# A two-layer graph network on one core: edge counts taken on half arrays, and the self part of the mixing moved to the start

## The chip, the cores and the metric

One core of a Trainium2 chip runs the kernel alone. The metric is the device time of one execution in microseconds (us). Three executions of the kernel before gave 2156.8, 2161.28 and 2163.81; the median, 2161.28, is the time before.

## The reference: what is computed

There are N = 6250 nodes with 128 features and E = 106250 directed edges, sorted by destination (every node has a loop edge, and every random edge is there in both directions).

```python
h = relu(layernorm(x))
msg = ew * (h[dst] @ W_i + h[src] @ W_j + ea @ W_e)     # first convolution
x1 = x + segment_sum(msg, dst) + h @ W_self
h1 = relu(layernorm(x1))
h2 = relu(mean_over_edges(h1[src]) @ W1_l.T + b1 + h1 @ W1_r.T)
h3 = mean_over_edges(h2[src]) @ W2_l.T + b2 + h2 @ W2_r.T
out = x1 + log_softmax(h3)
```

Per destination node the first convolution needs the weighted sum of h over its sources, the weighted sum of the edge attributes, and the sum of the weights (which multiplies `h @ W_i`). `h @ [W_self | W_i]` does not depend on the edges; it is called the self part here.

## The kernel before

The nodes are 49 blocks of 128. Edges are 831 tiles of 128, read in 70 groups of 12 tiles (1536 edges).

**The counts.** The second and third convolution use a matrix of edge counts between nodes, 49 x 49 blocks. Because the edges are sorted, four consecutive destination nodes share a window of at most 128 edges. For a window, `hot` (lines 1215 to 1242) builds on VectorE two one-hot arrays: `Rt` (128 edges x 128, the source's place in its block) and `Jt` (128 edges x 196, the source's block (49) times the place of the destination in the window (4)). One TensorE matmul, `Rt` loaded as weights and `Jt` streamed, gives the counts of the window. `hot` makes eight windows (an oct) at a time; `count` (lines 1244 to 1286) multiplies them in two parts of four windows each into two banks of PSUM (`pc`), and ScalarE copies the part (784 values per partition) out. 38 blocks are plain: their counts go as uint8 to `Cb` and by DMA to `c_d`. 13 blocks (BM = 36 and up) are also weighted: for the first convolution their aggregation is done with a weighted count matrix `Mt` rather than by gathering rows. The weight is split in three bf16 parts, multiplied into `Rt` and `RW` (line 1236), and each window takes three matmuls (lines 1261 to 1263). `weigh` (line 1305) then multiplies `Mt` with all 49 blocks of `H`, which stays in SBUF.

**Gathered groups.** For blocks below BM, `load_group` has GpSimd gather twelve times 128 rows of h from DRAM (`Dt<-h_d`, line 879), one indirect DMA after the other, into one of three buffers; `level1` (line 904) sums a group by destination with fp32 matmuls of 32 weight columns each, on four column tiles; `block_sum` (line 995) puts a block together. NGP = 52 groups are treated so. The last 20 groups (`load_q`, `level1_q`, line 948) need only edge attributes, no gather.

**A block of the first convolution.** `block_flip` (line 1029) transposes the two sums and the block of `H`, `block_mix` (lines 1057 to 1060) multiplies with the weights, among them 256 columns of the self part, and VectorE adds (lines 1066, 1074). Then come `block_norm`, `give` and `give_r` (line 1176, line 1183).

**The order.** Each engine has one queue in order. The program writes tasks with a tick number; `LAG` shifts one engine's share of a task; the tasks are sorted by tick. Eight ticks make a group. The count parts are spread over groups 1 to NGP-6 in proportion to weights (WM for a weighted part); extra work (Dq groups, weigh) comes in every EVERY ticks; a block's stages follow each other by GAPS. A wait for a semaphore of another engine holds everything behind it in that engine's queue.

**The dense stage.** After the counts the two layers of count-matrix products run (`dense`, line 1461, `cast`, lines 1394 and 1396, `take`, line 1477), with the gathers for the last eleven blocks (line 1500) beside them.

**The start.** `common_*` loads x into `H`, checks the shape of the edge list, normalises `H` in place, stores it to `h_d`, and fetches the windows' edges (`positions`, lines 480 to 490). `windows`, `flip_tables` and `node_counts` turn them into the tables `keyT` and `remT`.

## Time and profile before

| | |
|---|---|
| median of 3 executions | 2161.28 us |
| the profiled execution's own time | 2159.82 us |
| its span in the trace | 2157.9 us |
| TensorE matmul busy | 1399.0 us (65%) |
| VectorE busy | 1047.0 us (49%) |
| ScalarE busy | 794.4 us (37%) |
| GpSimd busy | 1002.4 us (46%) |

Busy times are sums over the span, in one profiled execution; idle time is the remainder. A group of instructions has one line of the kernel, one engine and one shape; matmuls are pipelined, so the mean of one is longer than the distance from one to the next. An fp32 matmul stands as two records.

### The profile page before, as it was taken

The numbers are of one execution on the slowest core, as the hardware profiler recorded it, in microseconds if no ns is written. First come the engines' busy times: TensorE is split into PE (matmuls) and PEld (weight loads), VectorE is DVE, ScalarE is ACT, GpSimd is POOL, SyncE is SP. The second block draws the span as 40 slices with busy tenths as digits, with TensorE's granted clock in tenths as the row PEclk, the third lists the DMA queues.
The fourth block names the chain that finished last, engine by engine and source line by source line (L and its number), as shares of the span: only waits on it lengthen the run. The fifth ranks groups of instructions, "written<-read, shape, count | busy, mean of one in ns | idle before, by whom it ended". The sixth has DMA issues, their size and how long they took to land. (4 is left out here: it accounts for less than half of the span.)

```text
span 2157.9 us, 27393 instructions
## 1 busy us (share of the span) xinstructions
PE 1399.0 (65%) x9615; PEld 1101.6 (51%) x9615; DVE 1047.0 (49%) x2057; ACT 794.4 (37%) x1230; POOL 1002.4 (46%) x1044
## 2 busy tenths in 40 slices
PE   0246667566665567667565655956787768777786
PEld 0135556455455456456454333745565546565555
DVE  6744545545454545455453553543344335445555
ACT  4122333323333333333333443533343334444445
POOL 4754443443434444444434455145555523555652
PEclk9988887778778788787887677988898888879999
DMA  7344433433333333333323446544454445455553
GB/s 233 94 114 137 128 87 95 133 97 97 118 93 110 103 100 113 113 102 95 107 72 107 137 125 189 139 123 132 128 157 124 134 124 162 119 148 154 137 163 104
DMA packets 320638, 266.99 MB, mean 124 GB/s; under 512 B 32329, under 2 KB 298084, under 8 KB 320500
## 3 DMA queue, kind: packets, MB, share of 16 engines
q1 hardware_dynamic: 272836, 189.44, 29.8%
q0 software_dynamic: 33552, 69.34, 12.4%
q10 hardware_dynamic: 14112, 6.43, 1.0%
q8 instruction: 79, 1.29, 0.2%
q14 instruction: 59, 0.48, 0.1%
HBM read 212.08 MB, written 53.00 MB: 123 GB/s over the span
## 5 line engine op out<-in xcount | busy, mean ns | idle before, releaser
L879 POOL DMA_INDIRECT Dt<-h_d,idx x624 | 607.4, 973 | 710.9 <-PE ps L904 519.6
L1500 POOL DMA_INDIRECT Dg<-g_d,idx x390 | 370.1, 949 | 393.6 <-PE ps L1535 181.2
L1461 PE MATMUL pc<-Kt,hi 128*128 128x512 f32 (+1 forms) x980 | 420.9, 432 | 54.9 <-issue 28.6
L1461 PE MATMUL pc<-Kt,lo 128*128 128x512 f32 (+1 forms) x980 | 400.0, 411 | 1.2 <-issue 1.1
L1277 ACT ACTIVATE Cb<-pc 128x784 uint8<-128x784 f32 x304 | 242.6, 823 | 257.6 <-remote 169.7
L1265 PE MATMUL pc<-Jt,Rt 128*128 128x196 bf16 x1216 | 172.9, 278 | 246.6 <-ACT Cb L1277 112.4
L1396 ACT ACTIVATE Kt<-Ut 128x2048 fp32r<-128x2048 uint8 (+1 forms) x140 | 254.0, 1820 | 147.9 <-PE pc L1461 63.7
L1394 DVE CAST Kt<-Ut 128x1536 fp32r<-128x1536 uint8 (+1 forms) x140 | 229.3, 1641 | 81.0 <-PE pc L1461 47.8
L1265 PEld LDWEIGHTS pc<-Jt,Rt 128*128 128x128 bf16 x1216 | 112.7, 107 | 299.8 <-issue 275.8
L1461 PEld LDWEIGHTS pc<-Kt,hi 128*128 128x128 f32 x980 | 205.4, 210 | 106.6 <-issue 47.8
L1461 PEld LDWEIGHTS pc<-Kt,lo 128*128 128x128 f32 x980 | 203.8, 208 | 38.4 <-issue 2.5
L1305 PE MATMUL ps<-Mt,H 128*128 128x128 f32 x1274 | 197.2, 315 | 27.0 <-issue 26.1
L1239 DVE TENSOR_TENSOR Jt<-ps,keyT 128x1568 bf16<-128x1568 bf16 x204 | 196.4, 968 | 26.1 <-remote 18.5
L1305 PEld LDWEIGHTS ps<-Mt,H 128*128 128x128 f32 x1274 | 185.1, 228 | 35.1 <-issue 34.0
L1277 ACT ACTIVATE Mt<-pc 128x784 f32<-128x784 f32 x104 | 85.2, 823 | 256.7 <-PE pc L1263 170.7
L1183 DVE TENSOR_TENSOR rt<-ps,bia 128x128 f32<-128x128 f32 x98 | 28.5, 291 | 273.8 <-remote 133.1
L1225 DVE TENSOR_TENSOR Rt<-ps,remT 128x2048 bf16<-128x2048 bf16 x102 | 123.9, 1215 | 75.3 <-remote 59.0
L1261 PE MATMUL pc<-Jt,Rt 128*128 128x196 bf16 x416 | 112.9, 271 | 24.7 <-ACT Mt L1277 20.9
L904 PE MATMUL ps<-Dt,Sw 128*32 128x257 f32 x1248 | 98.6, 458 | 33.6 <-issue 13.5
L1263 PE MATMUL pc<-Jt,RW 128*128 128x196 bf16 x416 | 111.9, 269 | 2.6 <-issue 2.6
L1262 PE MATMUL pc<-Jt,RW 128*128 128x196 bf16 x416 | 112.1, 269 | 0.4 <-issue 0.4
L995 PE MATMUL ps<-Pt,OH 128*128 128x257 f32 x252 | 76.5, 452 | 49.9 <-issue 27.5
(162 smaller groups left out, 1629.6 us busy)
## 6 DMA issues: line engine op xcount, KB each, us to landing
Ut<-c_d SPq DMA_DIRECT2D x126, 448.0 KB
Dt<-in_ea SPq DMA_DIRECT2D x208, 192.0 KB
c_d<-Cb SPq DMA_DIRECT2D x38, 784.0 KB
Dq<-in_ea SPq DMA_DIRECT2D x77, 192.0 KB
Dt<-h_d,idx POOLq DMA_INDIRECT x624
g_d<-ht ACTq DMA_DIRECT2D x98, 64.0 KB
r_d<-rt SPq DMA_DIRECT2D x98, 64.0 KB
sp<-g_d SPq DMA_DIRECT2D x14, 448.0 KB
```

Source lines behind the costliest of these rows:

```text
L879: e.indirect_dma_start(Dt[:, s, t, 0:128], None, h_d, bass.IndirectOffsetOnAxis(idx[:, c:c + 1], 0))\
L1225: link(e, e.tensor_tensor(pairs(R), every(ip[:, 0:128], 16), each(remT[:, 8 * k:8 * k + 16, :], 64), ALU.is_equal))
L1239: e.tensor_tensor(pairs(Jt[:, i % NJ, :, :]), every(ip, 8), each(keyT[:, 8 * k:8 * k + 8, :], 98), ALU.is_equal).then_inc(s_jr, 1)
L1261: e.matmul(dst, own, J, start=True, stop=False)
L1262: e.matmul(dst, RW[:, m % 2, 0, w, :], J, start=False, stop=False)
L1265: last = e.matmul(dst, own, J, start=True, stop=True)
L1277: e.activation(dst.rearrange("p q (w d) -> p w q d", d=4), src.rearrange("p w (q d) -> p w q d", d=4), ACT.Copy).then_inc(s_ce, 1)
L1305: last = e.matmul(ps[2][:, 0:128], H[:, q, :], Mt[:, q, :], start=(q == 0), stop=(q == NB - 1))
L1394: e.tensor_copy(dst, src).then_inc(s_kv, 1)
L1396: e.activation(dst, src, ACT.Copy).then_inc(s_ka, 1)
L1461: last = e.matmul(pc[:, k % AHEAD, 0:n], part[:, q, :], Kt[:, t % NK, j - q0, 0:n], start=(x == 0 and t % 2 == 0 and j == 0 and part is hi ...
L1500: e.indirect_dma_start(Dg[:, s, t, :], None, (g1_d, g2_d)[L], bass.IndirectOffsetOnAxis(idx[:, c:c + 1], 0)).then_inc(s_gg[s], 16)
```

## The change

Six things are changed together.

1. A window of at most 128 edges for four nodes becomes two half windows of at most 64 edges for two nodes each, in the upper and the lower 64 partitions of the same array. `Jt` has 98 columns instead of 196. Each window takes two matmuls of 64 rows and 98 columns instead of one of 128 rows and 196 columns; the halves go to different banks. The order of columns in `Cb`, `Mt` changes, and `take` and `block_flip` put it back (`in_order`).
2. The three weight parts are multiplied into `Jt` and `JW` (128 x 784) rather than into `Rt` and `RW` (128 x 1024).
3. The self part, `H @ [W_self | W_i]` with x added by an identity matmul, is computed for all blocks at the start (`self_flip`, `self_mix`), stored as `hw_d` (256 columns) and read back by `block_sum` in place of x. `block_flip` and `block_mix` lose the part of `H`. x stays in an array `X` of its own.
4. BM goes from 36 to 34: 15 weighted blocks. NGP becomes 49 instead of 52, and 23 instead of 20 groups are loaded without a gather; the plain blocks stay 38.
5. `level1` uses bank 1 of PSUM and not bank 0; there are four `Jt` and three `Rt` instead of three and two.
6. WM, EVERY, GAPS and LAG have other values; node counts are taken over 64 columns.

```diff
-BM = 36
+BM = 34
-GAPS = (5, 5, 6, 4, 4, 6)
-EVERY = 3
+GAPS = (5, 5, 8, 4, 4, 6)
+EVERY = 2
-WM = 1.5
+WM = 2.2
-    "block_sum.dve": -6, "hot.dve": -2, "block_norm.dve": -3, "count.act": 1,
-    "give.act": -1, "block_mix.act": 3, "load_q.dve": 3, "block_mix.dve": 1,
+    "block_sum.dve": -6, "hot.dve": -2, "block_norm.dve": -1, "count.act": 1,
+    "give.act": -1, "block_mix.act": 4, "load_q.dve": 3, "block_mix.dve": 3, "give_r.dve": 2,
-NJ = 3
-NR = 2
+NJ = 4
+NR = 3
...
-            here = rows[:, :, :].bitcast(F32)
+            here = rows[:, :, 0:64].bitcast(F32)
             for j in range(4):
-                link(e, e.tensor_scalar(here, wdl[:, :, :], float(j), None, ALU.is_equal))
+                h = 64 * (j // 2)
+                link(e, e.tensor_scalar(here, wdl[:, :, h:h + 64], float(j % 2), None, ALU.is_equal))
...
+        def self_flip(j):                       # 4 blocks of H transposed, one copy of 512 columns
+            def pe(e):
+                bank(e)
+                for o, b in enumerate(bs):
+                    last = e.transpose(ps[0][:, 128 * o:128 * o + 128], H[:, b, :], ident)
+            def act(e):
+                e.activation(hTs[:, j % 2, 0:n], ps[0][:, 0:n], ACT.Copy).then_inc(s_he, 1)
+        def self_mix(v):                        # 2 blocks
+            def pe(e):
+                for o, b in enumerate(bs):
+                    to = pc[:, v % 4, 256 * o:256 * o + 256]
+                    e.matmul(to, hTs[...], W[:, 0:2, :], start=True, stop=False, skip_group_check=True)
+                    last = e.matmul(to[:, 0:128], ident, X[:, b, :], start=False, stop=True, skip_group_check=True)
+            def act(e):
+                e.activation(hws[:, v % 3, 0:n, :], pc[:, v % 4, 0:256 * n], ACT.Copy).then_inc(s_hx, 1)
+            def sp(e):
+                e.dma_start(blocks(hw_d[256 * v:256 * v + 128 * n, :]), hws[...]).then_inc(s_hw[v % 3], 16)
...
-                for o, t in enumerate((AB[:, n % 2, 0:128], AB[:, n % 2, 128:256], H[:, b, :])):
+                for o, t in enumerate((AB[:, n % 2, 0:128], AB[:, n % 2, 128:256])):
...
-                e.matmul(ps[0][:, 0:256], T[:, 256:384], W[:, 0:2, :].rearrange("p k f -> p (k f)"), start=True,
-                         stop=False, skip_group_check=True)
-                e.matmul(ps[0][:, 0:128], T[:, 0:128], W[:, 2, :], start=False, stop=False, skip_group_check=True)
-                e.matmul(ps[0][:, 0:128], T[:, 128:256], W[:, 3, :], start=False, stop=True, skip_group_check=True)\
-                    .then_inc(s_li0, 1)
+                e.matmul(ps[0][:, 0:128], T[:, 0:128], W[:, 2, :], start=True, stop=False)
+                e.matmul(ps[0][:, 0:128], T[:, 128:256], W[:, 3, :], start=False, stop=True).then_inc(s_li0, 1)
...
-                    for part, to in ((1, RW[:, m % 2, 0, :, :]), (2, RW[:, m % 2, 1, :, :]), (0, own)):
-                        e.tensor_tensor(pairs(to), pairs(own), each(wpp[:, part, 8 * (m % 4):8 * (m % 4) + 8, :], 64), ALU.mult)
+                    for part, to in ((1, JW[:, m % 2, 0, :, :]), (2, JW[:, m % 2, 1, :, :]), (0, J)):
+                        found = e.tensor_tensor(pairs(to), pairs(J), each(wpp[:, part, 8 * (m % 4):8 * (m % 4) + 8, :], 49),
+                                                ALU.mult)
...
+                    products = [Jt[:, i % NJ, w, :]]
                     if mine:
-                        e.matmul(dst, own, J, start=True, stop=False)
-                        e.matmul(dst, RW[:, m % 2, 0, w, :], J, start=False, stop=False)
-                        last = e.matmul(dst, RW[:, m % 2, 1, w, :], J, start=False, stop=True)
-                    else:
-                        last = e.matmul(dst, own, J, start=True, stop=True)
+                        products += [JW[:, m % 2, a, w, :] for a in range(2)]
+                    for a, J in enumerate(products):
+                        for h in range(2):
+                            slot = slice(64 * h, 64 * h + 64)
+                            to = pc[:, 2 * (t % 2) + h, 128 * j:128 * j + 128].rearrange("p (d q) -> p d q", d=2)
+                            last = e.matmul(to[:, :, 0:NB], Rt[slot, i // 2 % NR, w + 8 * (i % 2), :],
+                                            J[slot, :].rearrange("p (d q) -> p d q", d=2),
+                                            start=(a == 0), stop=(a == len(products) - 1))
...
+        lag["load_group.dve"] = 10
+        for j in range(4):
+            self_flip(j)
+            if j:
+                self_mix(2 * j - 2)
+                self_mix(2 * j - 1)
         for i in range(8):
             flip_tables(i)
+            self_flip(4 + i)
+            self_mix(2 * i + 6)
+            self_mix(2 * i + 7)
```

## Rows read from the trace of the kernel before

**Rows 1.** The page, busy time of each engine (share of the span) and instructions.
```profile
PE 1399.0 (65%) x9615; PEld 1101.6 (51%) x9615; DVE 1047.0 (49%) x2057; ACT 794.4 (37%) x1230; POOL 1002.4 (46%) x1044
```
**Rows 2.** Windows of three stages: stretch, length, busy by engine, granted clock, DMA share, GB/s.
```profile
0.00:123.00 123.00, 14.47 (x80) 7.58 (x80) 72.52 (x227) 29.22 (x67) 76.85 (x78) 1.00 0.56 154
123.00:1306.00 1183.00, 743.70 (x6091) 603.71 (x6095) 595.78 (x1197) 412.94 (x710) 519.16 (x540) 0.79 0.37 108
1306.00:2158.00 852.00, 640.81 (x3448) 490.29 (x3440) 378.68 (x634) 352.25 (x455) 406.40 (x426) 0.87 0.51 140
```
**Rows 3.** Windows of a pause and of the work behind it.
```profile
647.00:657.00 10.00, 0.00 (x0) 0.00 (x0) 0.00 (x0) 0.00 (x0) 5.87 (x7) 0.72 0.47 126
658.00:674.00 16.00, 14.39 (x120) 12.37 (x120) 10.14 (x21) 8.62 (x15) 5.91 (x7) 0.89 0.47 138
```
**Rows 4.** Timeline about that pause: start, length, instruction, idle before and releaser.
```profile
646.21 0.50 PE L1265 MATMUL pc<-Jt,Rt 128*128 128x196 bf16 x4
653.75 0.94 POOL L879 DMA_INDIRECT Dt<-h_d,idx  x1 [0.30 <-issue]
657.24 1.54 ACT L1277 ACTIVATE Cb<-pc 128x784 uint8<-128x784 f32 x2 [11.97 <-remote]
```
**Rows 5.** Waits over the span: engine, line, waited for: us, times, longest.
```profile
POOL Dt L879 <- PE ps L904: 519.6, 45, 22.0
PE pc L1265 <- DVE Jt L1239: 25.7, 7, 10.9
```
**Rows 6.** Windows of the tile pc (the counts' matmuls and copies), counting stage.
```profile
123.00:1306.00 1183.00, 309.84 (x2464) 232.87 (x2464) 0.00 (x0) 326.84 (x408) 0.79 0.37 108
```
**Rows 7.** Timeline, counts' matmuls at the full and at the half clock.
```profile
600.49 0.25 PE L1261 MATMUL pc<-Jt,Rt 128*128 128x196 bf16 x1
600.57 0.25 PE L1262 MATMUL pc<-Jt,RW 128*128 128x196 bf16 x1
...
612.49 0.37 PE L1261 MATMUL pc<-Jt,Rt 128*128 128x196 bf16 x1
612.65 0.37 PE L1262 MATMUL pc<-Jt,RW 128*128 128x196 bf16 x1
```
**Rows 8.** Timeline, a group of short matmuls on four column tiles.
```profile
467.79 0.60 PEld L948 LDWEIGHTS ps<-Dq,Sq 128*32 128x32 f32 x24 [0.17 <-issue]
467.79 0.76 PE L948 MATMUL ps<-Dq,Sq 128*32 128x129 f32 x20
```
**Rows 9.** Groups by line, TensorE: count | busy, mean of one | idle before, releasers.
```profile
L1305 PE MATMUL ps<-Mt,H 128*128 128x128 f32 x1274 | 197.2, 315 | 27.0 <-issue 26.1
L1057 PE MATMUL ps<-W,Tb 128*128 128x256 f32 x98 | 38.8, 485 | 57.1 <-issue 26.1 <-ACT Pq L958 19.3 <-DVE rt L1183 11.0
L1029 PE MATMUL ps<-con,H 128*128 128x128 f32 x49 | 13.9, 285 | 0.0
L904 PE MATMUL ps<-Dt,Sw 128*32 128x257 f32 x1248 | 98.6, 458 | 33.6 <-issue 13.5 <-DVE x L1074 11.0 <-ACT Pq L958 4.9
L948 PE MATMUL ps<-Dq,Sq 128*32 128x129 f32 x462 | 22.9, 328 | 8.7 <-DVE rt L1183 4.4 <-DVE x L1074 3.8 <-issue 0.3
```
**Rows 10.** Groups by line, VectorE.
```profile
L1239 DVE TENSOR_TENSOR Jt<-ps,keyT 128x1568 bf16<-128x1568 bf16 x204 | 196.4, 968 | 26.1 <-remote 18.5 <-PE pc L1265 5.0
L1225 DVE TENSOR_TENSOR Rt<-ps,remT 128x2048 bf16<-128x2048 bf16 x102 | 123.9, 1215 | 75.3 <-remote 59.0 <-PE pc L1265 11.9 <-issue 4.2
L1236 DVE TENSOR_TENSOR RW<-Rt,ps 128x1024 bf16<-128x1024 bf16 x104 | 66.5, 681 | 76.1 <-PE pc L1263 61.4 <-remote 9.8 <-issue 4.2
```
**Rows 11.** Timeline, the start: the copies of the first two groups' sums.
```profile
99.07 0.39 ACT L914 ACTIVATE Pt<-ps 128x257 f32<-128x257 f32 x1 [16.43 <-remote]
122.98 0.39 ACT L914 ACTIVATE Pt<-ps 128x257 f32<-128x257 f32 x1 [23.53 <-remote]
```
**Rows 12.** Groups by line, ScalarE, and the copy in take.
```profile
L1042 ACT ACTIVATE Tb<-ps 128x384 f32<-128x384 f32 x36 | 17.7, 491 | 24.9 <-remote 21.9 <-PE ps L1029 3.0
L1477 DVE COPY aT<-pc 128x512 f32<-128x512 f32 (+1 forms) x20 | 13.2, 662 | 47.4 <-remote 27.5 <-PE pc L1461 15.9 <-issue 4.0
```

More of the change, by code:

```diff
@@ L150, in layout @@
     srcf = np.concatenate([srcp, np.zeros(256, np.int32)])
+    ewf = np.concatenate([ewp, np.zeros(256, np.float32)])
+    srcl, dstl, ewl = [np.concatenate([np.full(LEADW, v, a.dtype), a]) for a, v in ((srcf, 0), (dstf, FAR), (ewf, 0))]
     def fold(a):
@@ L903, in pe @@
                         t = 3 * i + j
[L904 removed]
+                        last = e.matmul(ps[1][32 * i:32 * i + 32, 0:257], Sw[:, s, t, :], Dt[:, s, t, :],
                                         start=(j == 0), stop=(j == 2), skip_group_check=True)
@@ L925, in sp @@
                     e.wait_ge(s_q1, x - 1)
+                else:
+                    for r in range(3):
+                        e.wait_ge(s_hw[r], 16 * len(range(r, NPAIR, 3)))
+                    e.wait_ge(s_hm, NPAIR)
                 edge_rows(e, Dq[:, :, :, 0:128], s, GQ0 + x, s_eq)
@@ L930, in dve @@
                     e.wait_ge(s_q1, x - 1)
+                else:
+                    for r in range(3):
+                        e.wait_ge(s_hw[r], 16 * len(range(r, NPAIR, 3)))
+                    e.wait_ge(s_hm, NPAIR)
+                    e.memset(Dq[:, s, :, 128:129], 1.0)
                 slot_weights(e, Sq, s, GQ0 + x).then_inc(s_sq1, 1)
@@ new lines, in pair_stored @@
+        def pair_stored(e, b):
+            e.wait_ge(s_hw[b // 2 % 3], 16 * (b // 2 // 3 + 1))
+        def self_flip(j):
+            bs = range(4 * j, min(4 * j + 4, NB))
+            bank = hand(0, s_he, j + 1)
+            def pe(e):
+                if j == 0:
+                    e.wait_ge(s_ln, 7)
+                    e.wait_ge(s_lw, 32)
+                bank(e)
+                for o, b in enumerate(bs):
+                    last = e.transpose(ps[0][:, 128 * o:128 * o + 128], H[:, b, :], ident)
+                last.then_inc(s_ht, 1)
+            def act(e):
+                if j == 0:
+                    e.wait_ge(s_one, 1)
+                e.wait_ge(s_ht, j + 1)
+                if j >= 2:
+                    e.wait_ge(s_hm, 2 * j - 2)
+                n = 128 * len(bs)
+                e.activation(hTs[:, j % 2, 0:n], ps[0][:, 0:n], ACT.Copy).then_inc(s_he, 1)
+            task("self_flip", pe=pe, act=act)
@@ new lines, in self_mix @@
+        def self_mix(v):
+            bs = range(2 * v, min(2 * v + 2, NB))
+            n = len(bs)
+            def pe(e):
+                e.wait_ge(s_he, v // 2 + 1)
+                if v >= 4:
+                    e.wait_ge(s_hx, v - 3)
+                for o, b in enumerate(bs):
+                    to = pc[:, v % 4, 256 * o:256 * o + 256]
+                    e.matmul(to, hTs[:, v // 2 % 2, 128 * (b % 4):128 * (b % 4) + 128],
+                             W[:, 0:2, :].rearrange("p k f -> p (k f)"), start=True, stop=False, skip_group_check=True)
+                    last = e.matmul(to[:, 0:128], ident, X[:, b, :], start=False, stop=True, skip_group_check=True)
+                last.then_inc(s_hm, 1)
+            def act(e):
+                e.wait_ge(s_hm, v + 1)
+                if v >= 3:
+                    e.wait_ge(s_hw[v % 3], 16 * (v // 3))
+                e.activation(hws[:, v % 3, 0:n, :].rearrange("p o f -> p (o f)"), pc[:, v % 4, 0:256 * n], ACT.Copy)\
+                    .then_inc(s_hx, 1)
+            def sp(e):
+                e.wait_ge(s_hx, v + 1)
+                e.dma_start(blocks(hw_d[256 * v:256 * v + 128 * n, :]), hws[:, v % 3, 0:n, :]).then_inc(s_hw[v % 3], 16)
+            task("self_mix", pe=pe, act=act, sp=sp)
@@ L1226, in dve @@
                                             ALU.is_equal))
+                if i >= NJ:
+                    e.wait_ge(s_cm, 2 * (i - NJ + 1))
+                J = Jt[:, i % NJ, :, :]
+                found = e.tensor_tensor(pairs(J), every(ip[:, 0:98], 8), each(keyT[:, 8 * k:8 * k + 8, :], 49),
+                                        ALU.is_equal)
                 if mine:
                     m = k - 4 * BM
+                    link(e, found)
                     if m >= 2:
                         e.wait_ge(s_cm, 2 * (octs.index((k - 2, True)) + 1))
-                    own = R[:, 8 * (i % 2):8 * (i % 2) + 8, :]
                     if m % 4 == 0:
@@ L1423, in free @@
                 if L == 0:
-                    e.wait_ge(s_tr, max(seq[b] for b in range(7 * j, 7 * j + 7)) + 1)
                     e.wait_ge(s_mm, 7 * (NB - BM))
@@ L1476, in dve @@
                     e.wait_ge(s_ll, ll_of_chunk[k - 2])
-                e.tensor_copy(aT[:, k % 2, 0:n], pc[:, k % AHEAD, 0:n]).then_inc(s_ge, 1)
+                for o in range(0, n, 128):
+                    last = e.tensor_copy(aT[:, k % 2, o:o + 128].rearrange("p (w h d) -> p w h d", h=2, d=2),
+                                         in_order(pc[:, k % AHEAD, o:o + 128]))
+                last.then_inc(s_ge, 1)
             task("take", dve=dve)
```

139 lines of the change are left out of this document (75 added, 64 removed).

## The prediction

> **What bounds the kernel now.** I read the page first, then windows by stage, then waits and timelines of the stage that the change touches. No engine is full: TensorE is busy 65% of the span [rows 1]. The windows show three stages [rows 2]: a start of 123 us in which TensorE has 14.5 us of work, a counting stage of 1183 us, and the dense stage of 852 us. The change works on the first two, so the second decides. There TensorE is busy 743.7 of 1183 us, VectorE 595.8, ScalarE 412.9, and the granted clock is 0.79, that is 58% of the time at 2.4 GHz and 42% at 1.2 (0.58 + 0.42/2 = 0.79).
>
> The missing 439 us of TensorE are mostly of two kinds. One is pauses in which TensorE, VectorE and ScalarE all stand: from 647 to 657 nothing runs but GpSimd's gathers [rows 3]. The matmuls of 646.21 end at 646.7 by the trace, the copy that they release begins at 657.24, 2.5 us after the last gather has been issued (653.75 + 0.94), and the trace names an unknown releaser [rows 4]. I can't say what holds TensorE there; it goes with a group's twelve gathers. The other kind is short waits between the engines: in the work behind that pause TensorE is busy 14.4 of 16 us and VectorE 10.1 [rows 3]. So between pauses TensorE leads with VectorE close, and the stage is the sum of TensorE's work, of waits in its queue, and of pauses that come with gathered groups. GpSimd itself isn't the bound: it waits 519.6 us for level1 to free a buffer [rows 5].
>
> **The count's matmuls.** Before, 1216 plain and 1248 weighted matmuls take 309.8 us of TensorE, 126 ns each [rows 6]. Back to back they are 84 ns apart at the full clock (600.49, 600.57) and 163 at the half (612.49, 612.65) [rows 7]; the remainder is the tail of each part. After, a plain window takes two matmuls of 98 columns and half the rows: 2432. A weighted window takes six: 15 x 4 x 8 x 6 = 2880, or 1440 pairs. The trace has no bf16 matmul of 98 columns and none on half the rows. Bounds for a pair, by the row of 196 columns: if the halves overlap fully, half of the old price, 42 and 82 ns (full, half clock); if columns don't matter and each costs what one costs now, 168 and 326. Nearest is the row of short matmuls on separate tiles of the array: 24 weight loads in 0.60 us and their matmuls in 0.76, 32 ns each [rows 8]. Two are 64 ns; at the half clock I double it, 128. Against 84 and 163 this is 0.58 x (-20) + 0.42 x (-35) = -26 ns per pair. For 2464 pairs: -64 us; the 192 more pairs of two more weighted blocks at about 90 ns: +17. Term: -47 us. By the bounds: full overlap 2464 x (-58) + 192 x 59 = -132 us; at one old price each 2464 x 117 + 192 x 234 = +333 us.
>
> The Trainium skill weighs against the change here: TensorE: Matmul & The Clock Gate, section LDWEIGHTS (loading the stationary operand), says that the time of a weight load goes by its columns and that fewer rows don't make it shorter; the change doubles the loads of 128 columns. The section The mechanism of the same page says that a load overlaps running matmuls only where the row group differs, and here the two halves alternate, so that it would favour the low end. The trace can't settle it: its loads of 32 columns come every 25 ns, those of 128 columns never closer than 84.
>
> **Other work of TensorE.** Two more weighted blocks in weigh: 196 records x (197.2/1274 = 155 ns) = +30 us. The self part leaves the blocks: 38.8 + 13.9 = -53 us [rows 9]. Three gathered groups fewer, 72 records x 79 ns = -6 us; three more without a gather, 72 x 50 ns = +4; block sums about even. TensorE in the counting stage: -47 + 30 - 53 - 2 = -72 us. Not all of this reaches the end: pauses and waits don't shrink with it. I take it by TensorE's share of the stage, 743.7/1183 = 0.63: **-45 us**.
>
> **VectorE.** Jt has 784 columns for 1568. Of 968 ns the part that goes by size, taken between this row and Rt's 1215 ns for 2048 columns, is (1215-968)/480 = 0.51 ns a column, so the new one is about 0.56 us (between 0.48, half, and 0.68, the price of the 1024-column product). 212 x 0.56 = 119 against 196: -77 us. The weight products: 156 x 0.68 = 106 before; 180 x 0.56 = 101 after, -5. Four more Rt: +5. Together -77 us [rows 10]. TensorE's waits put down to Jt are only 25.7 us [rows 5], and a deeper ring (four Jt) helps the same waits; I take half of them and a little for the norm chain: **-15 us** (between 0 and -77). The new link between Jt and its weight products adds a VectorE bubble of well under 0.1 us to 60 octs, behind it the products of the same oct; nothing.
>
> **Groups with a gather.** 49 for 52. A group brings at worst a pause like that of rows 3, 10 us, at best none; I take 5: **-15 us** (0 to -30).
>
> **The start.** The self part puts on TensorE 49 transposes (13.9 us by its rows), 98 records of 256 columns (38.8) and 98 of 128 columns (x added, 98 x 0.155 = 15): some 68 us by these rows, which are partly at the half clock, and in the start the clock is at 1.00. ScalarE gets 13 + 25 copies of 512 columns, 38 x about 0.6 us (between the 491 ns of 384 columns and the 823 of 784) = 23 us [rows 12]. SP gets 25 stores, 6.4 MB, and the 49 block loads double to 128 KB. TensorE has 108 us free in the start [rows 2], and the first group's sum is copied out only at 99.07, the second at 122.98 [rows 11], with gathers issued without a break up to 119. So it fits behind the gathers; where it doesn't, the first level1 and with it the fourth gather slip. Node counts lose about half of VectorE's work there (some 6 us), which covers a part. I take **+5 us** (-5 to +40). SP's stores stand ahead of the edge loads of group 3, which wait anyway.
>
> **Small.** ScalarE's sixteen more copies (0.82 us each, 13 us) and take's copies in pieces of 128 columns (20 x about 0.5 us more) lie beside TensorE; block_flip's copy gets shorter. Row order costs the same 784 values. Nothing, or +5 if take is late for a chunk. The schedule's constants I price at nothing from -20 to +20: nothing in the trace says which tick is better. The dense stage keeps its 140 units.
>
> **Sum.** -45 - 15 - 15 + 5 = -70 us on the profiled execution's 2159.82 (span 2157.9, 2 us outside it): 2090. The median of the runs is 1.5 us higher than the profiled one, which I neglect. **2090 us.**
>
> **Rivals.**
> *Weight loads set the pace (slower).* If a load of 128 columns costs what its matmul of 196 hides now, 84 ns apart, the pair costs 168 ns. Even at some 140 at the full clock and 200 at the half: 0.58 x 56 + 0.42 x 37 = +48 per pair, 2656 x 48 + 192 x 117 = +150 in place of -47, 0.63 of the difference is +124: 2214 us. It decides at about +21 ns per pair more than before, that is a matmul of 98 columns at over 53 ns. For it: doubled loads, +32% of the counting stage's TensorE records. Against it: rows 8. By the skill's rule on loads (TensorE: Matmul & The Clock Gate, LDWEIGHTS) this would be the case. It is also what a pause that grows with the number of TensorE's instructions would look like. Chance 0.25.
> *The halves overlap fully (much faster).* -132 for -47, and VectorE's relief counted whole on the stretches where it is late (-40 for -15): 0.63 x (-85) - 25 = -79 more: 2011 us. For it: four column tiles already overlap in rows 8, at 32 ns a matmul. Against: two instructions a window must still be issued. The skill's TensorEngine Tiling (Array Packing), section Tiling Modes, says that row tiles load and multiply in parallel; this would be its result. Chance 0.17.
> *Absorbed.* TensorE's saved time turns into longer pauses, since these end with the gathers of a group whenever TensorE comes to them: only the three groups are won and the two blocks are paid: within 0.3% of before, 2156 us. Speaks for it: the pause's end 2.5 us behind the last gather. Against: between pauses TensorE is the one that is full. Chance 0.12.
> *My forecast*, part of the overlap, 2045 to 2135 by its own bounds: chance 0.46.
>
> **How the numbers follow.** Faster: 0.46 - 0.02 + 0.17 = about 0.61 and a little from the rest; same 0.12 (0.3% is 6.5 us, about what a measurement can tell here); slower 0.26. The range leaves out the better half of the full overlap and the worse part of the weight-load case: 2015 to 2205.
>
> **What would show it.** In the profile after: consecutive 98-column matmuls of the count less than 42 ns apart at the full clock for right, over 53 for the slower rival; TensorE's busy time on pc below 280 us or above 350; Jt near 0.56 us; 49 bursts of gathers with pauses as before; the copy of the first group's sum not later than 104. I am wrong if the pauses grow in number or length, or if the first weighted block comes much later than 123 us.

## The result, and the profile after

The changed kernel takes 2267.36 us (median of 10 runs, 2258.81 to 2276.23), the kernel before 2163.87 (10 runs, 2151.62 to 2176.17): ratio 1.0484, 95% interval 1.0455 to 1.0513. It is slower by 103 us where 70 us less were forecast, and outside the range of 2015 to 2205. The profiled executions (spans 2257.7 and 2157.9) differ by 100 us.

The page after, answering [rows 1]: TensorE's instructions rise by a third, VectorE's and GpSimd's busy time fall.

```profile
PE 1410.6 (62%) x12756; PEld 1082.6 (48%) x12756; DVE 962.3 (43%) x2151; ACT 814.6 (36%) x1286; POOL 962.1 (43%) x1008
```

Windows by stage. The counting stage is cut here from the first copy of a group's sum (99 us before, 138 after) to the last count's copy; so the two windows of before, which [rows 2] cut at 123, stand first, and the three of after follow.

```profile
0.00:99.00 99.00, 11.67 (x56) 6.44 (x56) 63.73 (x212) 28.82 (x65) 61.58 (x62) 1.00 0.60 171
99.00:1306.00 1207.00, 746.50 (x6115) 604.84 (x6119) 604.57 (x1212) 413.34 (x711) 534.43 (x556) 0.80 0.37 108
```
```profile
0.00:138.00 138.00, 51.80 (x302) 44.20 (x302) 62.41 (x215) 49.57 (x104) 64.30 (x67) 0.88 0.57 170
138.00:1405.00 1267.00, 718.12 (x9014) 543.97 (x9018) 516.53 (x1238) 412.54 (x724) 490.35 (x516) 0.73 0.36 104
1405.00:2258.00 853.00, 640.66 (x3448) 494.43 (x3440) 383.41 (x698) 352.49 (x459) 407.47 (x426) 0.87 0.51 141
```

The loss is 39 us of start and 60 us of counting stage; the dense stage stays (852 and 853). In the counting stage TensorE and VectorE have less work than before (28 and 88 us less), yet TensorE's time that is not busy grows from 460 to 549 us.

It isn't the matmuls. The tile pc's windows in the counting stage, then five rows of its timeline at the full clock; they answer [rows 6, 7].

```profile
138.00:1405.00 1267.00, 248.50 (x5312) 171.08 (x5312) 0.00 (x0) 338.44 (x424) 0.73 0.36 104
```
```profile
609.96 0.22 PE L1346 MATMUL pc<-Jt,Rt 64*128 64x98 bf16 x2
610.01 0.26 PE L1346 MATMUL pc<-JW,Rt 64*128 64x98 bf16 x4
610.10 0.21 PE L1346 MATMUL pc<-Jt,Rt 64*128 64x98 bf16 x2
610.14 0.26 PE L1346 MATMUL pc<-JW,Rt 64*128 64x98 bf16 x4
610.24 0.21 PE L1346 MATMUL pc<-Jt,Rt 64*128 64x98 bf16 x2
```

Six matmuls of 98 columns, with their six weight loads, come every 0.14 us: 23 ns each, where one of 196 columns took 84 ns. The counts cost 61 us less of TensorE. The groups of VectorE and of weigh, answering [rows 9, 10]:

```profile
L1307 DVE TENSOR_TENSOR Jt<-ps,keyT 128x784 bf16<-128x784 bf16 x212 | 117.7, 560 | 128.7 <-remote 111.7 <-issue 9.7 <-PE pc L1346 4.0
...
L1318 DVE TENSOR_TENSOR JW<-Jt,ps 128x784 bf16<-128x784 bf16 x120 | 62.1, 559 | 252.4 <-PE pc L1346 198.0 <-remote 53.3
...
L1387 PE MATMUL ps<-Mt,H 128*128 128x128 f32 x1470 | 212.9, 309 | 1.2 <-issue 1.2
```

What grew is waiting. A new shape of it stands soon behind the start, beside a burst of gathers. TensorE's timeline (these matmuls and their weight loads are all it does, within one part of weighted windows, with no semaphore to wait for):

```profile
154.97 0.28 PE L1346 MATMUL pc<-JW,Rt 64*128 64x98 bf16 x1
156.49 0.28 PE L1346 MATMUL pc<-JW,Rt 64*128 64x98 bf16 x2 [1.23 <-issue]
157.92 0.24 PE L1346 MATMUL pc<-JW,Rt 64*128 64x98 bf16 x1 [1.15 <-issue]
159.32 0.24 PE L1346 MATMUL pc<-Jt,Rt 64*128 64x98 bf16 x1 [1.16 <-issue]
160.74 0.24 PE L1346 MATMUL pc<-Jt,Rt 64*128 64x98 bf16 x1 [1.19 <-issue]
```

A weight load stands between two of these matmuls, 0.7 us from either: TensorE starts one instruction per 0.7 us, where the rows at 610 us have one in about 12 ns. The trace of before hardly has such stalls: of neighbouring starts within the counts, with no wait for a semaphore between them, 10 lie 0.5 to 3 us apart there (8 us in all) and 171 after (135 us). What one sees before are the pauses of [rows 3, 4], and these do not grow: TensorE stands for more than 3 us 43 times in the counting stage, 284 us in all, and after 43 times for 287. What grows are the stops of up to 3 us, from 149 to 237 us.

The waits of the counting stage after, here from 142 to 1410 us (columns as in [rows 5]). The second row, which has plain and weighted windows, was 77.3 us before for the plain windows and 6 us for the weighted:

```profile
POOL Dt L892 <- PE ps L917: 634.5, 42, 26.2
...
PE pc L1346 <- issue: 236.4, 155, 12.4
```

And windows of three bursts of twelve gathers before and three after, cut 2.5 us behind the last issue; read the two instruction counts of TensorE, matmuls and weight loads.

```profile
639.80:656.10 16.30, 6.45 (x51) 5.33 (x48) 4.98 (x7) 4.18 (x8) 11.52 (x12) 0.86 0.65 193
...
771.80:788.10 16.30, 7.93 (x67) 6.73 (x65) 9.95 (x24) 3.49 (x7) 11.40 (x12) 0.79 0.40 105
...
1038.00:1054.30 16.30, 4.52 (x53) 2.93 (x51) 7.53 (x15) 5.06 (x10) 11.52 (x12) 0.79 0.52 156
```
```profile
663.00:679.30 16.30, 6.40 (x62) 5.64 (x54) 9.90 (x23) 3.25 (x6) 11.29 (x12) 0.69 0.37 101
...
926.60:942.90 16.30, 3.29 (x54) 2.73 (x55) 5.07 (x17) 3.04 (x7) 11.35 (x12) 0.67 0.41 109
...
1087.30:1103.60 16.30, 5.35 (x77) 4.26 (x70) 1.85 (x4) 2.43 (x5) 11.43 (x12) 0.66 0.54 146
```

Before and after, TensorE gets through some 100 to 150 instructions in a burst, though after they are shorter and more. Counted over the whole stage (every start of an instruction, waits among them, within 2.5 us behind a gather's issue against the rest), all engines together start 10.8 instructions per us near gathers before and 10.1 after, and 19.0 and 27.5 elsewhere. The median burst comes to its first pause of over 2 us after 6.9 us before and 4.5 us after. This is the theory that the experiments test: **near gathers the core starts about 10 to 11 instructions per us, whatever they are; a program with more of them for the same work stands longer.** Rivals: the plan and the start alone; traffic into SBUF; shorter windows that wait for ScalarE's copies.

### The profile page after: what moved, and what is told of

It reads as the page before. It is cut to its first block, busy times and chain, and to the rows that moved or that the text cites. A ratio compares the mean times of both kernels' runs of the same rounds, so it can differ in the third digit from the quotient of the medians.

```text
span 2257.7 us, 34063 instructions
## 1 busy us (share of the span) xinstructions
PE 1410.6 (62%) x12756; PEld 1082.6 (48%) x12756; DVE 962.3 (43%) x2151; ACT 814.6 (36%) x1286; POOL 962.1 (43%) x1008
## 4 chain that ended last, share of the span: by engine, by line
PE 45%; another core or an unknown queue 23%; issue 17%; ACT 8%; DVE 6%; DMA 1%; ACTq 0%; SPq 0%; DVEq 0%
PE pc L1545 16%; PE pc L1346 7%; PE ps L1387 6%; PE ps L917 4%; ACT Cb L1360 3%; PE ps L1017 2%; PE ps L1253 1%; PE ps L1622 1%; ACT Kt L1481 1%; PE ps L970 1%; PE pc L1077 1%; DVE Kt L1479 1%; PE ps L1136 1%; PE ps L1233 1%
## 5 line engine op out<-in xcount | busy, mean ns | idle before, releaser
L892 POOL DMA_INDIRECT Dt<-h_d,idx x588 | 565.5, 962 | 851.5 <-PE ps L917 675.0
L1346 PE MATMUL pc<-Jt,Rt 64*128 64x98 bf16 x3392 | 219.6, 235 | 353.0 <-issue 164.3
L1346 PEld LDWEIGHTS pc<-Jt,Rt 64*128 64x128 bf16 x3392 | 136.3, 108 | 436.3 <-issue 356.3
L1360 ACT ACTIVATE Mt<-pc 128x784 f32<-128x784 f32 x120 | 97.5, 823 | 354.4 <-remote 224.6
L1387 PE MATMUL ps<-Mt,H 128*128 128x128 f32 x1470 | 212.9, 309 | 1.2 <-issue 1.2
L1387 PEld LDWEIGHTS ps<-Mt,H 128*128 128x128 f32 x1470 | 200.4, 220 | 9.1 <-issue 4.1
L1307 DVE TENSOR_TENSOR Jt<-ps,keyT 128x784 bf16<-128x784 bf16 x212 | 117.7, 560 | 128.7 <-remote 111.7
L1318 DVE TENSOR_TENSOR JW<-Jt,ps 128x784 bf16<-128x784 bf16 x120 | 62.1, 559 | 252.4 <-PE pc L1346 198.0
L1346 PE MATMUL pc<-JW,Rt 64*128 64x98 bf16 x1920 | 114.7, 233 | 72.4 <-issue 72.1
L1346 PEld LDWEIGHTS pc<-JW,Rt 64*128 64x128 bf16 x1920 | 86.0, 110 | 83.2 <-issue 82.7
```

The costliest lines, as they stand in the source:

```text
L892: e.indirect_dma_start(Dt[:, s, t, 0:128], None, h_d, bass.IndirectOffsetOnAxis(idx[:, c:c + 1], 0))\
L1307: found = e.tensor_tensor(pairs(J), every(ip[:, 0:98], 8), each(keyT[:, 8 * k:8 * k + 8, :], 49), ALU.is_equal)
L1346: last = e.matmul(to[:, :, 0:NB], Rt[slot, i // 2 % NR, w + 8 * (i % 2), :], J[slot, :].rearrange("p (d q) -> p d q", d=2), start=(a == 0) ...
L1360: e.activation(dst, src, ACT.Copy).then_inc(s_ce, 1)
L1387: last = e.matmul(ps[2][:, 0:128], H[:, q, :], Mt[:, q, :], start=(q == 0), stop=(q == NB - 1))
```

## Experiments

Each ratio is to the kernel before measured beside it on the same chip. Its median there was 2167 us for e1 to e4, 2216 for e5 to e8, 2171 for e9 to e12, and on a fourth chip 2231 for e13 to e16 and 2239 for e17 and e18. So microseconds of different chips are not compared; where windows of traces are, the chip is named.

**The parts one by one, and instructions alone.** e1: half-window counts alone. e2: self part at the start alone. e3: both, with the plan's constants of before. e4: the kernel before with each counting matmul cut in two:

```diff
-    last = e.matmul(dst, own, J, start=True, stop=True)
+    for c in (0, 98):
+        last = e.matmul(dst[:, c:c + 98], own, J[:, c:c + 98], start=True, stop=True)
```

> The kernel before with the half-window counts alone (98 columns, two halves, deeper Jt and Rt rings); self part, plan and 13 weighted blocks as before. TensorE gets 4928 more instructions (2464 weight loads, 2464 matmuls). Theory 'instruction supply' (each pause of TensorE beside a burst of gathers, and the short waits by itself, grow with the number of TensorE's instructions): these are 78% of the 6282 that the whole change adds, so most of the 85 us of the counting stage, 2205 to 2245 us, granted clock there under 0.77. Rival 'start and plan' (the loss is from the self part ahead of the first group and from the rewritten plan): 2110 to 2150 us, as the forecast's terms for the matmuls have it.

> The kernel before with the self part at the start alone; counts over 196 columns, plan and 13 weighted blocks as before. TensorE's instructions hardly change (some 50 transposes and 100 matmuls move, 50 accumulating ones come on top). Theory 'instruction supply': only the start is lost, first Pt copy 25 to 40 us later, and given back in part by 53 us less of TensorE in the blocks: 2150 to 2185 us. Rival 'start and plan': the start costs 35 and nothing comes back: 2190 to 2210 us.

> The changed kernel with the plan's constants of before (36 plain blocks, window weight 1.5, every third turn, the old gaps and lags). Theory 'instruction supply': between the two, still slower than before, 2215 to 2260 us. Rival 'start and plan': without the new plan only the start is lost and the matmuls' gain stays: 2130 to 2165 us.

> The kernel before with each counting matmul of 196 columns cut into two of 98 columns over the same full weights: same columns, same order, same buffers, 4928 more TensorE instructions (a repeated weight load and a matmul for each of 2464). Theory 'instruction supply': slower by the same kind of pauses as the changed kernel and by the weight loads themselves (2464 x 43 to 64 ns = 106 to 158 us busy, 0.63 of it on the path = 67 to 100): 2250 to 2330 us, with longer waits put down to issue (over 200 us in the counting stage against 77). Rival 'start and plan': only the weight loads' busy time, 2220 to 2260 us, and waits by issue as before (77 us).

Measured: e1 2251.9 us, 1.0418 [1.0374, 1.0461]; e2 2209.3, 1.0192 [1.0149, 1.0235]; e3 2273.1, 1.0475 [1.0424, 1.0526]; e4 2254.0, 1.0418 [1.0362, 1.0474]. The new plan and the two more weighted blocks neither cost nor give anything (e3 against the change's 1.0484). The half-window counts lose 4.2%, a little more than the theory had (e1's 2252 and e3's 2273 us lie above their ranges), and so does e4, which only has the same 4928 instructions more. e4's counts also take longer (338 us of TensorE for 310), and its waits put down to issue did not grow as expected (86 us on the plain windows' line for 77), so it proves little alone; but the stalls within the counts came with it, 104 of 0.5 to 3 us for 10 (e1 has 126). e2 fell where the rival had it: 37 us of start, and 9 of stage, although 53 us of work by the forecast's prices left the blocks (TensorE's busy time in the stage fell by 22). So two parts cost, and the theory as it stood explained only the first. The counting stages of e1 and e4:

```profile
106.00:1383.00 1277.00, 728.57 (x8579) 550.63 (x8583) 504.39 (x1211) 410.11 (x710) 530.41 (x552) 0.72 0.35 102
```
```profile
99.00:1401.00 1302.00, 788.76 (x8583) 664.46 (x8587) 604.75 (x1212) 415.94 (x711) 533.11 (x556) 0.77 0.35 100
```

All four keep the rate near gathers: 10.8, 10.1, 10.1, 11.1 per us (elsewhere 26.0, 19.2, 26.4, 24.4).

**Without gathers, and with instructions that do nothing.** e5 and e6 put four plain transfers issued by SP in the place of a group's twelve gathers, in the kernel before and the changed one. e7 and e14 add waits long since met on TensorE, with the gathers and without; e12 adds them on VectorE.

```diff
-    e.indirect_dma_start(Dt[:, s, t, 0:128], None, h_d, ...).then_inc(s_ga[s], 16)
+    e.dma_start(Dt[:, s, 3 * v:3 * v + 3, 0:128], h_d[r0:r0 + 384, :]...).then_inc(s_ga[s], 16)
```
```diff
+    e.wait_ge(s_jr, i + 1)
+    e.wait_ge(s_te, 8)
+    e.wait_ge(s_lw, 32)
     last = e.matmul(dst, own, J, start=True, stop=True)
```

> The kernel before without its gathers in the counting stage: the 12 gathered tiles of a group are replaced by 4 plain transfers of as many bytes from fixed rows, issued by SP beside the edge rows, so the sums over neighbours are of other rows. Theory 'quota beside gathers' (so far: within GpSimd's bursts and 2.5 us behind them TensorE starts 8.1, 7.9, 8.4, 7.4, 7.9 and 8.8 instructions per us in six kernels whose programs differ by a third, and 15 to 23 outside): without bursts the 354 us of TensorE idle in them mostly go, counting stage 1206 us down to 900 to 1050, in all 1880 to 2020 us. Rival 'traffic' (the pauses come from the bytes moved into SBUF, whoever issues them): 2130 to 2170 us. Rival 'buffers' (TensorE waits for ScalarE's copies and VectorE's tables): 2100 to 2160 us, with waits by Cb and Jt as before.

> The same edit on the changed kernel. Theory 'quota beside gathers': the third more of instructions costs nothing now and the forecast's terms for matmuls, self part and VectorE hold, so 20 to 80 us below the kernel before without gathers, apart from 30 us of start. Rival 'traffic': 2240 to 2280, slower than its partner by the same 100 us. Rival 'buffers' (shorter windows wait for the copies of ScalarE): slower than its partner by 40 to 90 us.

> The kernel before with 2882 more TensorE instructions that only wait for semaphores long since reached, one or two ahead of each counting matmul; 0.05 us each in the trace. No matmul or weight load is added. Theory 'quota beside gathers', if every instruction counts: instructions started per us of burst stay at 7.5 to 9 with the waits among them, and the time grows by 100 to 190 us (2882 at 15 to 23 per us outside the bursts). Rival (only weight loads or matmuls make the pauses): the rate in bursts rises to 11 or more with the waits counted, and the time grows by under 60 us.

> Control: the kernel without gathers in the counting stage (plain transfers from fixed rows in their place) with the 2882 more waits on TensorE that cost 52 us (ratio 1.024) beside gathers. Quota theory: outside bursts instructions are nearly free, 0.773 to 0.785 of before (0 to 25 us over the kernel without gathers). If the waits' own time makes it (2882 x 0.05 us = 144 us of TensorE's queue), 0.795 to 0.84.

> The kernel before with 2242 more instructions on VectorE, waits for semaphores long since reached, 11 ahead of each counting table; TensorE's program is as before. If the quota is one for all engines together (10.1 to 11.1 instructions per us in bursts), TensorE's own rate in bursts falls from 8.0 to 7.0 or less and the time grows by 40 to 120 us, as with waits on TensorE. If it is TensorE's own (its instruction supply), nothing moves: within 12 us of before.

Measured: e5 1714.7 us, 0.7733 [0.7708, 0.7759]; e6 1712.4, 0.7726 [0.7702, 0.7751]; e7 2267.9, 1.0240 [1.0205, 1.0276]; e14 1736.4, 0.7806 [0.7752, 0.7860]; e12 2223.7, 1.0253 [1.0191, 1.0316]. Counting stage of e5, then start and counting stage of e6:

```profile
86.00:844.00 758.00, 619.88 (x6123) 518.70 (x6127) 609.41 (x1221) 407.93 (x711) 0.00 (x0) 0.96 0.57 171
```
```profile
0.00:113.00 113.00, 46.88 (x302) 41.31 (x302) 64.77 (x220) 49.03 (x103) 24.89 (x30) 0.96 0.63 193
113.00:832.00 719.00, 594.14 (x9010) 466.10 (x9014) 510.43 (x1234) 404.65 (x725) 0.00 (x0) 0.92 0.62 185
```

The gathers cost 500 us of 2216, more than any theory had it (the traffic is the same in bytes, in more packets than before, so the traffic rival falls; what goes with the gathers is GpSimd's issuing, their own queue and the scattered rows). Without them the changed kernel is no longer slower: its stage is 39 us shorter and its start 27 us longer. In that stage TensorE idles 109 us against 120, though it waits longer for ScalarE's copies of the counts, 61 us against 38; so the buffers' rival has a real term, too small to make the kernel slower. Waits that do no work cost 52 us beside gathers, half of what was expected, but at 10.7 starts per us as ever (TensorE's own 8.3 with the waits among them); the rival had the time and missed the rate. Without gathers they cost 16 us (0.0073 of the ratio, with intervals that touch, so the size is uncertain). And e12 speaks to whose limit it is: with 2242 more instructions on VectorE, all engines together keep 11.0 per us near gathers while TensorE's own rate falls from 8.1 to 6.9. That it stands for VectorE's tables, delayed by the waits, is not what the trace shows: TensorE waits 43 us for `Jt` in e12's stage and 45 in that of before. The limit is one for all engines. The counting stage of e12 follows, with TensorE's program untouched; it is 72 us longer than that in the trace of before, the medians on one chip 53 us apart:

```profile
97.00:1376.00 1279.00, 743.13 (x6121) 606.59 (x6125) 618.41 (x1212) 415.32 (x710) 532.76 (x557) 0.77 0.35 102
```

**Bytes or issue.** e15 gathers half rows, as many gathers with half the bytes.

```diff
-    e.indirect_dma_start(Dt[:, s, t, 0:128], None, h_d, ...)
+    e.indirect_dma_start(Dt[:, s, t, 0:64], None, h_d.rearrange("n (two f) -> (n two) f", two=2), ...)
```

> The kernel before with gathers of 64 columns in place of 128 (half rows, the other half of the tile is zero, so the sums are of other numbers): as many gathers, half their bytes. If the limit goes with the issue of gathers by GpSimd: 0.98 to 1.01 of before, 10 to 11 instructions per us in bursts. If it goes with their bytes: the bursts' idle of 355 us halves, 0.90 to 0.95.

Measured: 2219.9 us, 0.9951 [0.9914, 0.9988], 10.5 per us. Half the bytes change the time by 0.5%, so the gathers' bytes are not the cost. Their number wasn't varied, so it stays open what about them counts: GpSimd's issuing, their queue or their packets (as many in e15).

**Spreading the gathers.** e8 holds each three of a group's gathers for two more parts of the counts; e11 holds each single one for its twelfth of nine parts; e16 does so in the dense stage as well (four `dense` tasks, each half a unit); e18 spreads over ten parts and five tasks. The counting windows and dense units of the expectations are these parts (four windows each) and tasks: `s_cm` and `s_dm` count them. e9 and e10 are e8's pacing on the changed kernel and on e1; e13 and e17 are e11's on e1 and e16's on the changed kernel. `c0` is the number of parts planned when the group is. The lines are e11's.

```diff
     for t in range(group_tiles(g)):
+        if c0 and t and c0 + 9 * t // 12 <= len(parts):
+            e.wait_ge(s_cm, c0 + 9 * t // 12)
         e.indirect_dma_start(Dt[:, s, t, 0:128], None, h_d, ...)
```

> The kernel before with GpSimd's 12 gathers of a group in four threes, each three held until two more counting windows are through. Theory 'quota beside gathers' with a store that fills during a burst and drains behind it (first pause 4 to 8 us into a burst of 15): threes of 3.75 us mostly end before it, TensorE's pauses over 3 us fall from 43 to under 20 and the time to 2000 to 2100 us. With a quota per gather (125 instructions by 12 gathers) nothing changes: 2140 to 2175 us. Rival: the gathers, late by the pacing, are waited for by level1 (2180 to 2260 us, waits of L904 for Dt).

> The changed kernel with the pacing of the last experiment (threes of gathers, each held for two more counting windows), nothing else. Theory 'quota beside gathers' (all engines together start 10.1 to 11.1 instructions per us while gathers go out in twelves, 14.7 when paced; the changed kernel has 5800 more in the stage): the change still costs more instructions than the paced stage takes for nothing, 2030 to 2120 us, 0 to 90 over the paced kernel before. Rival 'only pauses over 3 us count, and pacing removes them': the forecast's gain shows, 1960 to 2010 us.

> The half-window counts alone with the same pacing. Quota theory: 2020 to 2090 us. Rival: 1960 to 2010 us, since the matmuls' gain of 40 us shows and the start is not lengthened.

> The kernel before with single gathers, each held until its twelfth of nine counting windows is through. If a pause starts only some 4 us or more into a run of gathers (a store that fills, as first pauses at 4 to 8 us read), single ones never reach it: TensorE's pauses over 3 us go from 37 with threes to under 15, 1930 to 2010 us. Rival (the limit goes with the time that gathers are under way, however spread, or the pacing now delays level1): 2020 to 2100 us.

> Half-window counts with single paced gathers. Forecast's terms (matmul pairs 47 us less, weigh 30 more, VectorE 77 less) with the limit mostly gone: 0.87 to 0.89 of before, at or under the 0.893 that single pacing gave with full windows. Quota theory with a limit still felt (16.3 instructions per us near gathers, 4900 more to start): 0.895 to 0.92.

> Single paced gathers, and in the dense stage the gathers of a group too, each held until its twelfth of four dense units is through. If the dense stage's 204 us of TensorE idle are in part pauses beside bursts: 0.86 to 0.885 of before. If that stage is bound by matmuls of 512 columns, with few instructions per us: 0.89 to 0.90, as single pacing alone.

> The changed kernel with single paced gathers in the counting stage and the dense stage. If the limit is still felt near single gathers (half counts alone: 0.900 against 0.893 with full windows): 0.885 to 0.91 of before, over the 0.874 of the kernel before so paced; 20 to 30 us of that is the longer start. If the forecast's terms now hold: 0.85 to 0.875.

> The kernel before with single paced gathers spread over ten counting windows in place of nine, and over five dense units in place of four. If the pauses left (30 over 3 us, 144 us) come from gathers that still follow each other closely: 0.86 to 0.87. If level1 now waits for its rows, or nothing is left to spread: 0.875 to 0.89.

| | us | ratio [95%] | starts per us near gathers |
|---|---|---|---|
| e8 threes, before | 2030.7 | 0.9167 [0.9113, 0.9221] | 14.7 |
| e9 threes, changed | 2066.0 | 0.9517 [0.9464, 0.9570] | 19.1 |
| e10 threes, half counts | 2015.3 | 0.9275 [0.9223, 0.9328] | 18.8 |
| e11 singles, before | 1942.1 | 0.8931 [0.8875, 0.8987] | 16.3 |
| e13 singles, half counts | 2016.7 | 0.9004 [0.8937, 0.9072] | 20.6 |
| e16 singles in both stages, before | 1952.7 | 0.8744 [0.8694, 0.8794] | 16.1 |
| e17 singles in both stages, changed | 2048.7 | 0.9153 [0.9109, 0.9196] | 20.1 |
| e18 wider, before | 1931.8 | 0.8610 [0.8567, 0.8653] | 16.6 |

Waits in GpSimd's loops are worth 8 to 14%. Counting stage of e11, then counting and dense stage of e18:

```profile
98.00:1090.00 992.00, 693.75 (x6115) 565.30 (x6119) 604.83 (x1212) 408.94 (x711) 535.58 (x557) 0.85 0.46 131
```
```profile
103.00:1095.00 992.00, 704.06 (x6115) 571.85 (x6119) 603.88 (x1211) 408.18 (x710) 533.06 (x553) 0.84 0.45 131
1095.00:1930.00 835.00, 634.94 (x3448) 489.23 (x3440) 379.16 (x634) 353.17 (x456) 406.56 (x426) 0.87 0.52 143
```

The same work takes 992 us where it took 1207; what goes is TensorE's time not busy (460 to 298 us), and its busy time too (746 to 694, at a granted clock of 0.85 for 0.80). A store that fills during a burst and drains behind it fits, but isn't shown: near gathers the rate is no longer the same for all programs, the denser one has the higher. Little can be read from these rates themselves, since spread gathers have nearly the whole stage near them (841 of 992 us in e11, 761 of 1207 before). And pauses over 3 us fell only from 43 to 37 in e8, not under 20, and to 30 in e11, not under 15 as expected; they are shorter (284 to 144 us in all in e11). e10 came out between its two ranges.

Pacing the dense stage too, e16, gives 0.874 for 0.893. The traces of e11 and e16 seem to say that nothing came of it (854 and 853 us of dense stage), but they are of two chips. On the chip of e16 the dense stage with its gathers unpaced took 881 us (e15), as on that of e5 to e8 (881 in e8), so pacing it is worth some 28 us there, of the 42 by which the two ratios differ. The dense stage of e15, the counting stage of e13, and the counting and dense stage of e16, all on one chip:

```profile
1337.00:2218.00 881.00, 647.30 (x3444) 496.41 (x3436) 378.38 (x634) 352.15 (x455) 408.59 (x426) 0.85 0.47 134
```
```profile
107.00:1117.00 1010.00, 688.31 (x8575) 522.30 (x8575) 504.65 (x1211) 410.51 (x709) 531.22 (x552) 0.79 0.44 129
```
```profile
103.00:1096.00 993.00, 704.19 (x6119) 573.86 (x6123) 602.91 (x1211) 408.89 (x710) 533.21 (x554) 0.86 0.45 131
1096.00:1949.00 853.00, 643.82 (x3444) 497.05 (x3436) 379.35 (x634) 352.52 (x455) 408.45 (x426) 0.86 0.49 140
```

e18's dense stage is 18 us shorter again.

With the gathers spread, the half counts lose little where they lost 4.2%, but they don't win: e13 against e11 has 0.900 and 0.893, with intervals that overlap, on two chips; on one chip, with the same pacing of the counts, their stage takes 1010 us for the 993 of e16. The whole change stays 4.7% behind (e17 against e16, 0.9153 and 0.8744, a little outside what was expected): its start ends at 140 us for 103, its counting stage takes 1040 for 993, its dense stage 868 for 853. e18 beats both kernels of this case, by 14% and 18%.

## Why the prediction was wrong

**The step that failed** is in "The count's matmuls" and the sum behind it: I priced the change in TensorE's busy time, took 0.63 of it to the path, and left the pauses as they were, or growing with groups only (5 us for a gathered group). I had the right sentence among the rivals, in one clause ("what a pause growing with the number of TensorE's instructions would look like"), tied it to a price of weight loads that the rows spoke against, and worked out no time for it. The trace I had holds the count of starts near gathers against elsewhere (10.8 and 19.0 per us). One program's rates don't prove a limit, but they would have raised the question whether the bursts ration instructions and not busy time, and the stage's 5963 more would then have been a term of its own. What the runs showed in its place: near gathers the core starts 10.1 to 11.1 instructions per us whatever they are, and e7's waits cost 52 us for 2882, 18 ns each. At that price, an estimate, 5963 more come to 107 us; the stage came out 60 us longer where the forecast's terms have 75 less, 135 us apart. The second step that failed is the start, 39 us for 5. And the forecast would not have come true without gathers either: e6 and e5 take the same time (1712.4 and 1714.7 us), since a stage 39 us shorter stands against a start 27 us longer.

Point by point:

- *Matmul pairs, -47 us.* Right in kind, low in size: -61 with two more weighted blocks. At the full clock the halves overlap as in the second rival (23 ns a matmul; under 42 was the mark for right). The Trainium skill's rule against it (TensorE: Matmul & The Clock Gate, LDWEIGHTS: a load's time goes by its columns, not its rows) doesn't decide here, since loads of 64 rows and 128 columns come every 23 ns with their matmuls. The trace agrees with the Trainium skill's section The mechanism on the same page, by which loads overlap where the row group differs. Two readings in the prediction were off. The +32% of records fits the whole program (9615 to 12756); in the counting stage matmuls rise from 6115 to 9014, by 47%. And loads of 128 columns do stand closer than 84 ns in the trace of before: the first two of a plain part start 32 ns apart at 148.60 us. Only the following ones keep the distance.
- *TensorE in all, -72 us.* It was -28. Weigh's +30 was +16; but at a granted clock of 0.73 for 0.80 the remaining work got dearer. In e1, which has no other work less, pc takes 85 us less and all the rest 67 us more. What lowers the clock isn't separated here; it is low in the kernels with more standing time and in those with half windows (0.79 in e13 against 0.86 in e16, on one chip).
- *VectorE, -77 us, -15 on the path.* Busy -88: Jt 560 ns as estimated. No gain on the path can be seen; VectorE's own waits grew.
- *Groups with a gather, -15.* 49 bursts came, as said. But a group brings more standing after than before: in a burst and 2.5 us behind it TensorE stands 10 us after for 8 before (438 us by 42, 364 by 46), since its starts there are the same 130 or so, and the work that they hold is less.
- *The start, +5 (to +40).* +39, at the upper end. TensorE has room, as I said, but the self part stands ahead of the key tables and level1 in queues that are served in order, and meets the pause that the gathers make anyway. The start of after; between its first and second row all engines but GpSimd stand, from about 97 to 105 us:

```profile
96.55 0.60 ACT L1086 ACTIVATE hws<-pc 128x512 f32<-128x512 f32 x1 [9.97 <-remote]
...
104.95 1.02 ACT L816 ACTIVATE remT<-ps 128x1024 bf16<-128x1024 f32 x1 [7.80 <-remote]
...
106.03 1.12 PE L810 MATMUL ps<-con,rcm 128*128 128x128 f32 x4 [19.68 <-ACT remT L816]
...
137.56 0.39 ACT L927 ACTIVATE Pt<-ps 128x257 f32<-128x257 f32 x1 [9.21 <-PE ps L917]
```

  The last row answers [rows 11]; GpSimd has issued its three groups by 102.7 and stands until level1 frees a buffer at 137.8. "Fits behind the gathers" was an argument from busy time again. Even without gathers (e6 against e5) it costs 27 us.
- *Small, plan, dense stage: nothing.* Right (e3; 852 and 853).
- *Rivals.* Absorbed came nearest in kind, as saved work turned into standing time, though not into longer pauses; the slower rival's 2214 came nearest in sign, but neither its price (over 53 ns a matmul) nor its place was true.

**What the limit is.** Instruction fetch was my next thought, since an instruction queue in the DMA list grows with TensorE's program: 79 packets of 16 KB for 20,322 recorded instructions of TensorE, 257 to a packet. Its rows before and after:

```profile
q8 instruction: 79, 1.29, 0.2%
```
```profile
q8 instruction: 104, 1.70, 0.3%
```

The Trainium skill says that fetching the next 16 KiB block is mostly hidden (Runtime: NRT & Kernel Launch, Instruction fetch mechanics), and the traces agree: within the pause of [rows 3] no instruction packet moves, and none within the trickle after (queues by packets, MB and share, 647 to 657 before, 154 to 167 after):

```profile
q1 hardware_dynamic: 1381, 0.67, 24.3%
q0 software_dynamic: 288, 0.59, 22.7%
```
```profile
q0 software_dynamic: 322, 0.66, 19.4%
```

Pauses also begin at no fixed place in such a packet's worth of instructions, and a limit common to all engines (e12) isn't TensorE's fetch. What the limit is stays open, and so does its form: half windows lengthen the short stops (256 us in e1 for 149) and not the pauses over 3 us (263 for 284), while waits on VectorE lengthen these (363 us in e12) and not the short ones (152). The Trainium skill describes one thing that bears on instructions of every engine: the records that they write as they run, whose block can hold up the engines when its internal store fills (NOTIFIC — the notification-queue block, Overflow: three behaviours, one of which stalls the engine). No run here shows that it is this. It matters, because every timed execution of this case comes with its span and clock and so was probably recorded: whether an execution without records has these pauses was not tried.

## What to carry over

Ask of a stage with pauses not only how much work a change takes off an engine but how many instructions of all engines it adds, and count starts per microsecond beside the suspected cause and away from it: a rate that stays the same for different programs points to a limit, and it prices the change. Where bursts of gathers make such pauses, spread them by waits on the consumer's progress before anything else is tuned; here that gave up to 14%, where taking 61 us off the matmuls gave nothing. Work put into an empty stretch of an in-order queue isn't free if what the next stage needs stands behind it.

## What the runs showed of the hardware that I had not expected

- Beside twelve gathers in a row, 1.25 us apart, all engines together start 10.1 to 11.1 instructions per us in nine programs that start 18 to 28 elsewhere; in the slow phases TensorE starts one per 0.7 us. Half the bytes gathered change the time by 0.5% (e15), with plain transfers of as many bytes the time is 0.77 of before (e5), and waits count like matmuls in the rate (e7, e12).
- Matmuls on two row halves in turn, 64 rows by 98 columns with a weight load each, come every 23 ns at 2.4 GHz (after, 610 us); 196 columns over 128 rows take 84 ([rows 7]).
- The kernel before took 2167, 2216 and 2171 us (medians) on three chips, and 2231 and 2239 on a fourth. With the dense stage's gathers unpaced, that stage took 847 to 857 us on the chips of e1 to e4 and e9 to e12, and 873 to 902 on the other two.
